# Attention over pairs of images: keys of both images stacked on the partitions, whole-height score and rest products

### What is the reference?

```python
embs = relu(x @ We1 + be1) @ We2 + be2
kq = relu(x @ Wk1 + bk1) @ Wk2 + bk2
K, Q = (kq[..., :D_ATTN], kq[..., D_ATTN:])
scores = einsum('bqd,bkd->bqk', Q, K)
A = softmax(scores, axis=-1)
return einsum('bqk,bkd->bqd', A, embs)
...
h = h + attn(layernorm(h))
h = h + ffn(layernorm(h))
```

### Which lines change?

Keys are kept for both images: rows 0 to 63 of kT hold image 0, rows 64 to 127 image 1 (by three copies on ScalarE), and a third run of columns holds what the rest needs. Queries are kept by two copies into the matching half of the rows, zeros elsewhere, so a product over all 128 rows gives the scores of one image; the rest's scores are one product instead of three. The turned rest is made by products 128 columns wide. The attention sums of image 1 go to bank 5, and the side products of both images are issued before the wait for rest_T. On GpSimd the split of hid part 0 is moved ahead of the variance of pair t+2.

```diff
@@ -137,7 +137,8 @@
         at = 4 * WIDE + 2 * HTW
         h0 = shared[:, at:at + 6 * XD].rearrange("p (k c d) -> p k c d", k=2, c=3)
         at += 6 * XD
-        prob = shared[:, at:at + 3 * TOK].rearrange("p (c k) -> p c k", c=3)
+        prob_flat = shared[:, at:at + 3 * TOK + REST]
+        prob = prob_flat[:, 0:3 * TOK].rearrange("p (c k) -> p c k", c=3)
         st1 = sb("st1", [128, 3, 6])
         mv1 = sb("mv1", [128, 3, 2])
         rs1 = sb("rs1", [128, 2, 3])
@@ -145,8 +146,8 @@
         xnT_hi = sb("xnT_hi", [D, 2 * TOK], f32r)
         xnT_lo = sb("xnT_lo", [D, 2 * TOK], f32r)
         hid_hi, hid_lo = [p.rearrange("p (m n) -> p m n", m=2) for p in part[4:6]]
-        kT = sb("kT", [DA, 2 * TOK])
-        qT = sb("qT", [DA, WIDE])
+        kT = sb("kT", [128, SIDE + TOK])
+        qT = sb("qT", [128, WIDE])
         emb = sb("emb", [128, 3, XD])
         nmax = sb("nmax", [128, 3])
         rsum = sb("rsum", [128, 3])
@@ -389,6 +390,9 @@
         def table_bank(k):
             return B[5 - k % 2][:, 0:2 * BLK * (HALF + 1)].rearrange("p (e b n) -> p e b n", e=2, b=BLK)
 
+        def attended(c):
+            return B[5][:, 0:XD] if c == 1 else B[7][:, c * XD:(c + 1) * XD]
+
         def chunk(rows, c):
 
 
@@ -574,28 +578,22 @@
                 pe.wait_ge(s_q, t + 1)
                 for m in range(2):
                     last = pe.matmul(B[4][:, m * TOK:(m + 1) * TOK], chunk(qT, m),
-                                     kT[:, m * TOK:(m + 1) * TOK], start=True, stop=True)
+                                     kT[:, m * SIDE:m * SIDE + TOK], start=True, stop=True)
                 last.then_inc(s_sc, 1)
-
-
-                for m, at, key, n in ((0, 0, 0, TOK), (1, 0, STARTS[1], SIDE), (1, SIDE, TOK, REST)):
-                    first = SIDE + m * REST
-                    last = pe.matmul(B[5][m * REST:(m + 1) * REST, at:at + n], qT[:, first:first + REST],
-                                     kT[:, key:key + n], start=True, stop=True)
-                last.then_inc(s_sc, 1)
+                pe.matmul(B[5][:, 0:TOK], chunk(qT, 2), kT[:, 0:TOK], start=True, stop=True).then_inc(s_sc, 1)
 
             def turn_prob(t):
 
 
-                flat = prob[:].rearrange("p c k -> p (c k)")
                 for c in range(3):
                     pe.wait_ge(s_exp, 3 * t + 1 + c)
                     at = c * TOK + (REST if c == 1 else 0)
-                    pe.transpose(B[2][0:SIDE, c * 128:(c + 1) * 128], flat[:, at:at + SIDE], ident_s[:])
+                    pe.transpose(B[2][0:SIDE, c * 128:(c + 1) * 128], prob_flat[:, at:at + SIDE], ident_s[:])
                     if c == 1:
-                        pe.transpose(B[3][:, REST:REST + 128], flat[:, SIDE:SIDE + 2 * REST], ident_s[:])
+                        pe.transpose(B[3][:, REST:REST + 128], prob_flat[:, SIDE:SIDE + 2 * REST], ident_s[:])
                 for m, to in ((0, 128 + REST), (1, 0)):
-                    last = pe.matmul(B[3][m * REST:(m + 1) * REST, to:to + REST], prob[:, 2, SIDE:TOK],
+                    at = 2 * TOK + SIDE - m * REST
+                    last = pe.matmul(B[3][:, to:to + REST], prob_flat[:, at:at + 128],
                                      ident_s[:, m * REST:(m + 1) * REST], start=True, stop=True)
                 last.then_inc(s_ta, 1)
 
@@ -603,15 +601,15 @@
 
                 pe.wait_ge(s_emb, t + 1)
                 pe.wait_ge(s_pa, t + 1)
+                for m in range(2):
+                    pe.matmul(attended(m), side_T[:, m, :], emb[0:SIDE, m, :], start=True, stop=False)
                 pe.wait_ge(s_pd, t + 1)
                 for m in range(2):
-                    to = B[7][:, m * XD:(m + 1) * XD]
-                    pe.matmul(to, side_T[:, m, :], emb[0:SIDE, m, :], start=True, stop=False)
-                    pe.matmul(to, rest_T[:, REST_AT[m], :], emb[:, 2, :], start=False, stop=True)
+                    pe.matmul(attended(m), rest_T[:, REST_AT[m], :], emb[:, 2, :], start=False, stop=True)
                 for m in range(2):
-                    pe.matmul(B[7][m * REST:(m + 1) * REST, 2 * XD:3 * XD], side_T[:, 2, m * REST:(m + 1) * REST],
+                    pe.matmul(attended(2)[m * REST:(m + 1) * REST], side_T[:, 2, m * REST:(m + 1) * REST],
                               emb[0:SIDE, m, :], start=True, stop=False)
-                pe.matmul(B[7][:, 2 * XD:3 * XD], rest_T[:, REST_AT[2], :], emb[:, 2, :], start=False,
+                pe.matmul(attended(2), rest_T[:, REST_AT[2], :], emb[:, 2, :], start=False,
                           stop=True).then_inc(s_o, 1)
 
             def step(t, par):
@@ -843,8 +841,10 @@
             def keep_k(t):
                 act.wait_ge(s_kq, t + 1)
                 wait(act, s_sc, 2 * t)
-                act.activation(kT[:], B[2][0:DA, 0:2 * TOK], ACT.Identity,
-                               bias=bkq_s[0:DA, :]).then_inc(s_k, 1)
+                for m, to, first, n in ((0, 0, 0, TOK), (1, SIDE, TOK, TOK), (1, 0, STARTS[1], SIDE)):
+                    last = act.activation(kT[m * DA:(m + 1) * DA, to:to + n], B[2][0:DA, first:first + n],
+                                          ACT.Identity, bias=bkq_s[0:DA, :])
+                last.then_inc(s_k, 1)
 
             def normalise_h1(t, par):
 
@@ -995,7 +995,9 @@
             dve.memset(rest_T[:], 0.0)
             dve.memset(hid[:, 2:4, 2 * TOK:WIDE], 0.0)
             dve.memset(hT[:, :, 2 * TOK:WIDE], 0.0)
-            dve.memset(qT[:, 2 * TOK:WIDE], 0.0)
+            dve.memset(qT[:], 0.0)
+            dve.memset(kT[:], 0.0)
+            dve.memset(prob_flat[:, 3 * TOK:], 0.0)
             dve.memset(minus_s[:], -1.0).then_inc(s_const, 1)
 
             dve.wait_ge(s_wt, 16)
@@ -1033,8 +1035,11 @@
             def keep_q(t):
                 dve.wait_ge(s_kq, t + 1)
                 wait(dve, s_sc, 2 * t)
-                dve.tensor_scalar(qT[:, 0:2 * TOK], B[2][DA:2 * DA, 0:2 * TOK], bkq_s[DA:2 * DA, :], None,
-                                  ALU.add).then_inc(s_q, 1)
+                for m in range(2):
+                    last = dve.tensor_scalar(qT[m * DA:(m + 1) * DA, m * TOK:(m + 1) * TOK],
+                                             B[2][DA:2 * DA, m * TOK:(m + 1) * TOK], bkq_s[DA:2 * DA, :], None,
+                                             ALU.add)
+                last.then_inc(s_q, 1)
 
             def keep_emb(t):
                 dve.wait_ge(s_em, t + 1)
@@ -1107,7 +1112,7 @@
                 wait(dve, s_lg, t - 1)
                 dve.wait_ge(s_o, t + 1)
                 for c in range(3):
-                    last = dve.scalar_tensor_tensor(out=h1[:, par, c, :], in0=B[7][:, c * XD:(c + 1) * XD],
+                    last = dve.scalar_tensor_tensor(out=h1[:, par, c, :], in0=attended(c),
                                                     scalar=rinv[:, c:c + 1], in1=h0[:, par, c, :],
                                                     op0=ALU.mult, op1=ALU.add)
                 last.then_inc(s_h1, 1)
@@ -1425,12 +1430,12 @@
                     split_x(t + 3, 1 - par, 1)
                 if there(t + 4):
                     split_x(t + 4, par, 0)
+                if there(t + 1):
+                    split_hid0(t + 1)
                 if there(t + 2):
                     pool.wait_ge(s_mv1, t + 3)
                     wait(pool, s_xn, t + 2)
                     rstd(t + 2, mv1, rs1, s_r1)
-                if there(t + 1):
-                    split_hid0(t + 1)
                 if there(t):
                     pool.wait_ge(s_mv2, t + 1)
                     wait(pool, s_xm, t)
```

### Where does the old version spend its time?

How to read it: one execution, slowest core, us unless ns; L and a number is a source line. 1 busy time by engine, 2 the same in 40 slices (tenths; PEclk the granted TensorE clock), 3 DMA queues, 4 the chain that set the end, 5 groups by cost and what they waited for, 6 DMA issues and landing times.

```text
span 1167.5 us, 24858 instructions
## 1 busy us (share of the span) xinstructions
PE 988.3 (85%) x6953; PEld 872.0 (75%) x6953; DVE 678.3 (58%) x2286; ACT 681.7 (58%) x1541; POOL 669.5 (57%) x772
## 2 busy tenths in 40 slices
PE   3799999999999999999999999999836759986750
PEld 3688888888888888888888888888724548975650
DVE  1466666666666666666666666666547784532110
ACT  1476676676677677667667667766526515453310
POOL 2555666666665565566666666656200047788875
PEclk9799999999999999999999999999855557998885
DMA  9233333332332332332333233231220011233232
GB/s 346 84 91 98 117 91 90 121 94 87 119 98 87 111 105 89 99 115 90 91 121 93 87 121 97 87 117 41 70 48 2 0 32 44 39 42 41 39 30 26
DMA packets 99293, 99.33 MB, mean 85 GB/s; under 512 B 34239, under 2 KB 89023, under 8 KB 99007
## 3 DMA queue, kind: packets, MB, share of 16 engines
q1 hardware_dynamic: 87999, 90.56, 25.2%
q0 software_dynamic: 11264, 8.40, 5.2%
HBM read 70.92 MB, written 27.98 MB: 85 GB/s over the span
## 4 chain that ended last, share of the span: by engine, by line
PE 66%; POOL 11%; DVE 9%; issue 8%; DMA 3%; ACT 1%; SPq 1%; ACTq 0%; DVEq 0%; POOLq 0%
PE bank L382 12%; PE bank L383 10%; PE bank L384 10%; POOL out L1464 8%; PE bank L566 8%; PE bank L576 4%; PE bank L609 4%; PE bank L531 4%; DVE st L1057 3%; PE bank L610 3%; PE bank L614 2%; PE bank L583 2%; POOL xs L1454 2%; PE bank L612 2%; DVE rest_T L1099 2%
## 5 line engine op out<-in xcount | busy, mean ns | idle before, releaser
L1394 POOL TENSOR_TENSOR parts<-xs,parts 128x858 fp32r<-128x858 f32 x128 | 260.2, 2033 | 306.3 <-ACT parts L819 306.3
L836 ACT ACTIVATE shared<-bank,bup_s 128x352 f32<-128x352 f32 x256 | 134.4, 549 | 106.2 <-PE bank L384 106.1
L382 PE MATMUL bank<-parts 128*128 128x286 f32 (+1 forms) x448 | 149.8, 334 | 25.3 <-POOL parts L1394 14.8
L384 PE MATMUL bank<-parts 128*128 128x286 f32 (+1 forms) x448 | 141.5, 316 | 0.0
L383 PE MATMUL bank<-parts 128*128 128x286 f32 (+1 forms) x448 | 141.1, 315 | 0.0
L1454 POOL DMA_INDIRECT xs<-xm_dram,row x64 | 65.3, 1020 | 105.5 <-DVE row L1319 86.3
L819 ACT CAST parts<-xs 128x858 fp32r<-128x858 f32 x128 | 115.3, 902 | 12.6 <-DMA xs<-in_x 12.6
L1464 POOL DMA_INDIRECT out<-lg_y,row x64 | 103.6, 1618 | 27.7 <-issue 17.7
L1406 POOL TENSOR_TENSOR rs<-rs,half_s 128x3 f32<-128x3 f32 x128 | 109.4, 854 | 10.0
L382 PEld LDWEIGHTS bank<-parts 128*128 128x128 f32 x448 | 87.0, 194 | 32.3 <-issue 20.2
L1110 DVE SCALAR_TENSOR_TENSOR h<-bank,rinv,shared 128x136 f32<-128x136 f32 x192 | 57.1, 352 | 87.1 <-PE bank L614 87.1
(11 more groups left out here) (208 smaller groups left out, 2413.2 us busy)
## 6 DMA issues: line engine op xcount, KB each, us to landing
xs<-in_x SPq DMA_DIRECT2D x64, 858.0 KB, 4.6
w_s<-in_w SPq DMA_DIRECT2D x2, 2048.0 KB
out<-h SPq DMA_DIRECT2D x64, 56.0 KB
xm_dram<-xm SPq DMA_DIRECT2D x64, 56.0 KB
out<-h SPq DMA_DIRECT2D x64, 55.5 KB
xm_dram<-xm SPq DMA_DIRECT2D x64, 55.5 KB
shared<-in_txt SPq DMA_DIRECT2D x64, 32.0 KB, 4.2
out<-h SPq DMA_DIRECT2D x64, 32.0 KB
```

What stands on the lines that cost most here:

```text
L382: pe.matmul(to, w_lo, x_hi, start=start, stop=False)
L384: return pe.matmul(to, w_hi, x_lo, start=False, stop=stop)
L836: act.activation(hid[:, m, 0:2 * TOK], UP[m][:, 0:2 * TOK], ACT.Relu, bias=bup_s[:, m:m + 1]).then_inc(s_ra, 1)
L1394: pool.tensor_tensor(xs_lo[:, part, :], xs[:, par, part, :], xs_hi[:, part, :].bitcast(f32), ALU.subtract).then_inc(s_xl, 1)
```

### What were the times without the change?

| what | value |
|---|---|
| median of 3 runs | 1166.51 us (1165.81 to 1167.82) |
| profiled execution: its own time, its span | 1169.63 us, 1167.5 us |
| granted TensorE clock, mean | 0.908 |
| PE busy (matmul) | 988.3 us, 85% |
| VectorE, ScalarE, GpSimd busy | 58%, 58%, 57% |
| chain that ended last | PE 66%, POOL 11%, DVE 9%, issue 8% |
| one query copy (line 1036) to the next | 12.63 us (502.02 to 514.65) |
| first score product in the timeline of one step | 502.76 us; a step later, by the same 12.63 us, 515.39 us |

### What was expected?

TensorE hardly idles in the 12.63 us pair loop; late queries add 0.65 us and TensorE saves 0.47, so +0.18 us a pair, +11 us over 62 pairs: 1178 us, range 1160 to 1194.

### What happened to the run time?

Run time went up by 2.0%.

The changed kernel took 1190.36 us (median of 4, 1188.82 to 1192.07) beside 1167.05 us for the kernel before. The ratio is 1.0201 with a 95% interval of 1.0183 to 1.0219, so it is 23.3 us slower. The forecast was 1178 us: the right side, inside the range, and half of the size.

A forecast was written before the change was run, and what follows sets the result against it.

The forecast's parts named there:

- how late the scores start: Pair loop: late variance and longer query copies start TensorE's scores 0.45 to 0.85 us late, 0.65 in the middle.
- The normalise: VectorE's normalise, started at 513.09, needs the variance, now ending at 513.5 to 513.8: it starts 0.4 to 0.7 us late.
- The query copies: On VectorE, behind the normalise: keeping the queries as two copies takes 0.15 to 0.2 us longer.
- The slack: Before TensorE's scores: queries ready at 515.24, scores began at 515.39, so hardly any slack.
- Savings of TensorE: Score products, attention sums and turned rest together: -0.47 us a pair.
- The wide scores: TensorE's score products: six instructions of 176 columns take 0.98 us instead of 1.24, saving 0.26, idle 0.20 included.
- The attention sums: On TensorE, with side products first they wait for side_T alone and start about 0.28 us sooner.
- The turned rest: On TensorE it loses its idle 0.17 us but loads weights twice as wide: about 0.07 us more.

The follow-up runs named there:

- the version whose queries come early: The changed kernel, GpSimd's order as changed, with VectorE's normalise_h0 moved behind the query copies of the next pair: 1134.94 us, ratio 0.9718.

### Why was the prediction right in its direction and wrong in its size?

**The main cause.** The kernel got slower because GpSimd's variance of the pair after next was moved behind a split that has to wait for a cast, and VectorE has the query copies behind the normalise that needs that variance. TensorE waits 1.04 us a pair for the queries, a wait that the kernel before does not list. With that order alone put back, the changed kernel took 1156.0 us instead of 1190.4, under the 1167.3 us of the kernel before. With that order alone moved in the kernel before, it took 1205.9 us. The forecast named this chain, and both runs bear it out.

**The step that failed: how late the scores start.** The mechanism was right; this term of the sum was too small. The forecast put it at 0.45 to 0.85 us a pair, 0.65 in the middle; it was 0.87, counted from the first up product (6.77 instead of 5.90 us behind it). Three parts of that term were each 0.06 to 0.08 us too small against the middle of what was said.
- The normalise: 0.4 to 0.7 later was said, from the first up product on it came 0.63 later (4.22 instead of 3.59 us behind it). That is inside what was said. GpSimd's power in the variance took 1.01 us instead of the 0.85 that was put in, because VectorE's split of part 1 ran beside it; with that split moved away it took 0.85.
- The query copies: two of them take 0.83 us where the one took 0.59. That is +0.24, and 0.15 to 0.2 was said.
- The slack: the 0.15 us between the end of the query copy and the start of the scores was read as a little slack ("hardly slack", and 0.05 to 0.1 was taken off). It is the hand-over from one engine to the other: the changed kernel, where TensorE plainly waits, has the same 0.15 (515.42 to 515.57). There was no slack. The queries held TensorE back in the kernel before already: the scores started 1.48 us behind the first product of the embeddings, and 1.39 in the version whose queries come early.

**Savings of TensorE: 0.47 forecast, 0.51 measured.** The wide scores saved 0.39 (0.85 against 1.24 us) and not 0.26; 0.11 of that is there only behind a wait of TensorE, since in a version without that wait they took 0.96, near the 0.98 that was forecast. The attention sums start 0.26 sooner behind the copy of side_T, 0.28 was said. The turned rest costs 0.12 until that copy, 0.07 was said. So the sum was nearly right partly by luck: the 0.11 that the wait gave, which nobody counted, more than made up for the two smaller misses.

**Why a miss of 0.2 us doubled the result.** The net is a difference of two terms of like size: +0.65 - 0.47 = +0.18 forecast, +0.87 - 0.51 = +0.36 measured, 12.63 to 13.00 us a step. A term that comes out a third larger than forecast doubles the net.

**What the savings are worth without this chain.** They do not add up to the forecast 0.47 us a pair, 29 us, either. In the kernel before, the attention sums changed alone gained 1.4 us and not the 16 that 0.26 us a pair make, since TensorE then waited 0.45 instead of 0.21 us for GpSimd's split ahead of the key products. The wide scores alone gained 9.9 us. All three without the order gained 11.3, where the sum of the savings had promised 29. The early split takes the wait ahead of the key products away, in the changed kernel too, but there the scores wait for the queries behind them, so nothing of it reaches the time.

**What the order is worth once the queries are free.** With VectorE's normalise moved behind the query copies of the next pair, and ScalarE's rounding of patches behind the exponentials, the same early split gains: 1115.9 us with it and 1137.3 us without. That version is 4.4% faster than the kernel before.

### What carries over to other kernels?

An operation that is moved up in an engine's list pushes back all that it passes; follow the result of the passed one through the list of its reader, since what stands behind it there may be the thing that the bottleneck waits for. Read the gap between a producer's end and its consumer's start in a place where the consumer surely waits before calling it slack. When the forecast is a difference of two terms of like size, the range of each goes whole into the net, and the reader's list may be the better thing to mend: here the kernel took 1115.9 us with the normalise and the patch rounding moved, and 1156.0 with the early split undone.

### What did the runs show of the hardware that was not expected?

GpSimd and VectorE hold each other up when both work in SBUF. GpSimd's power on 128x3 elements takes 0.85 us away from VectorE's split of 352 columns and 1.01 where that split still runs; a multiplication on 128x3 takes 0.19 away from it and 0.58 beside it. VectorE's split in turn took 0.81 us in the kernel before, where it began while GpSimd's split ran, and 0.55 in the changed kernel, where it began as that ended. The Trainium skill says on the page "SBUF — State Buffer", section "SBUF: two separate sides", that the two share a pair of ports which the first to start holds for a whole instruction, VectorE's operations with two inputs in SBUF among them, while the other is blocked. The rows agree, and they speak for a whole block and against a slower pace: VectorE's split ends at the same distance behind GpSimd's, whenever it started.

With the turned rest changed alone, in the kernel before, with GpSimd's order put back and with the attention sums changed alone, GpSimd's split had 0.29, 0.43, 0.56 and 0.68 us still to run (medians of some 30 steps). VectorE's took 0.67, 0.81, 0.94 and 1.07 us, and ended 0.38 to 0.39 us behind GpSimd's in all four: each further us of overlap costs a whole one. GpSimd's small operation behind it ended 0.04 to 0.05 us behind VectorE's split in all four. One step with the order put back, and one with the sums alone:

```profile
504.79 0.95 POOL L1404 TENSOR_TENSOR parts<-shared,parts 128x352 fp32r<-128x352 f32 x1
505.20 0.93 DVE L1027 TENSOR_TENSOR parts<-shared,parts 128x352 fp32r<-128x352 f32 x1 [0.41 <-ACT parts L839]
...
510.38 0.94 POOL L1402 TENSOR_TENSOR parts<-shared,parts 128x352 fp32r<-128x352 f32 x1
510.64 1.07 DVE L1028 TENSOR_TENSOR parts<-shared,parts 128x352 fp32r<-128x352 f32 x1 [0.41 <-ACT parts L844]
```

Ahead of some products of another height or width TensorE lost 0.17 to 0.20 us: ahead of the 64-wide score products and of the 64-wide turned rest in the kernel before (0.20 and 0.17 idle), and not ahead of the 128-wide ones that took their place. The Trainium skill, page "TensorEngine Tiling (Array Packing)", section "Key Properties", says that changing the tiling mode drains the engine. The rows agree in part: going back from these 64-wide products to 128-wide ones, no idle time is listed in the kernel before, while 0.18 us is listed ahead of the last attention sums, which follow 64-wide ones. For the turned rest nothing was gained up to the copy of side_T, since its wider products take longer themselves: from the first turn to that copy it became 1.14 us from 1.02.
